# Row maxima subtracted by VectorE, and one exponential of 1024 elements per attention group

**Profile.** One profiled execution on the slowest core, in us unless ns is written; L12 is line 12 of the kernel. 1 busy time (PEld: TensorE's weight loads), 2 busy tenths in 40 slices (PEclk: granted clock), 3 DMA queues, 4 the chain that ended last, 5 costly groups with the idle time before them and its releaser, 6 DMA issues. The chain is left out here.

```text
span 25675.3 us, 345042 instructions
## 1 busy us (share of the span) xinstructions
PE 19856.8 (77%) x119756; PEld 16548.5 (64%) x119756; DVE 16496.2 (64%) x29201; ACT 11382.2 (44%) x28980; POOL 17626.2 (69%) x16423
## 2 busy tenths in 40 slices
PE   2667977688677986689677886779766896779878
PEld 1556765677656774667656775567656776567767
DVE  6677557665677656765676656775577656776552
ACT  2344434544444444544345444444445443454441
POOL 0677767777677777777677776777677776777700
PEclk9879988899878997799878998799887998889997
DMA  5736665476646665467645766466654766457766
GB/s 195 194 111 206 205 175 129 140 224 198 165 123 179 212 201 143 117 207 213 167 122 157 223 199 159 119 194 202 188 145 121 222 199 169 127 169 217 205 190 197
DMA packets 2408264, 4509.68 MB, mean 176 GB/s; under 512 B 568545, under 2 KB 1602273, under 8 KB 2258273
## 3 DMA queue, kind: packets, MB, share of 16 engines
q1 hardware_dynamic: 1881936, 3395.72, 44.2%
q0 software_dynamic: 524288, 1074.79, 16.8%
q10 hardware_dynamic: 272, 16.78, 0.2%
HBM read 2905.89 MB, written 1596.46 MB: 175 GB/s over the span
## 5 line engine op out<-in xcount | busy, mean ns | idle before, releaser
L1241 POOL DMA_INDIRECT at_G<-table,at_idxg x16384 | 17515.6, 1069 | 6124.5 <-issue 4955.5
L1279 ACT ACTIVATE at_E<-at_S,at_mx 128x64 f32<-128x64 f32 x16384 | 4057.8, 334 | 1685.5 <-DVE at_mx L1388 1677.8
L1335 PE MATMUL kc_attention<-kc_ident,at_M 128*128 128x128 f32 x16384 | 2807.7, 343 | 1975.7 <-DVE at_M L1396 1975.6
L1423 DVE SCALAR_TENSOR_TENSOR at_x<-kc_attention,kc_pb,at_x 128x256 f32<-128x256 f32 x1024 | 495.5, 484 | 5723.5 <-PE kc_attention L1360 5501.3
L1335 PEld LDWEIGHTS kc_attention<-kc_ident,at_M 128*128 128x128 f32 x16384 | 2643.5, 252 | 2148.1 <-issue 2144.7
L1326 PE MATMUL kc_attention<-at_vals,at_PT 128*128 128x68 f32 x16384 | 2337.1, 303 | 908.1 <-DVE at_S L1380 685.0
L1326 PEld LDWEIGHTS kc_attention<-at_vals,at_PT 128*128 128x128 f32 x16384 | 2271.7, 220 | 1067.8 <-issue 700.6
L1285 ACT ACTIVATE at_KM<-kc_attention,kc_headmask 128x256 f32<-128x256 f32 x4096 | 1601.9, 473 | 3053.9 <-PE kc_attention L1335 3053.7
L1396 DVE TENSOR_TENSOR at_M<-at_G,at_wtsc 128x2048 f32<-128x2048 f32 x1024 | 2343.6, 2289 | 938.8 <-DMA at_G<-table,at_idxg 935.2
L362 PE MATMUL kc_ring<-kc_wkv,tb_xn 128*128 128x256 f32 x9216 | 2264.7, 393 | 330.7 <-DVE tb_T L378 273.7
L1350 PE MATMUL kc_attention<-at_KM,at_Qm 128*128 128x256 f32 x8192 | 2223.0, 420 | 200.4 <-ACT at_KM L1285 199.9
(11 more groups left out here) (228 smaller groups left out, 29905.2 us busy)
## 6 DMA issues: line engine op xcount, KB each, us to landing
table<-tb_T SPq DMA_DIRECT2D x2304, 256.0 KB
pl_mt<-pool_matrices SPq DMA_DIRECT2D x576, 596.0 KB
at_G<-table,at_idxg POOLq DMA_INDIRECT x16384
cv_xr<-x_padded SPq DMA_DIRECT2D x288, 640.0 KB
st_x<-in_x SPq DMA_DIRECT2D x288, 512.0 KB, 9.6
tb_x<-in_x SPq DMA_DIRECT2D x288, 512.0 KB
x<-cv_x SPq DMA_DIRECT2D x288, 512.0 KB
dc_x<-x SPq DMA_DIRECT2D x576, 256.0 KB, 4.0
```

The lines of the kernel that those rows point to most:

```text
L1241: pool.indirect_dma_start(self.G[n % 2][:, i, :, :].rearrange("p a c -> p (a c)"), None, entries[i % HEADS], bass.IndirectOffsetOnAxis(ap= ...
L1279: last = act.activation(self.E[:, p, h, p2, :], self.S[:, p, h, p2, :], ACT.Exp, bias=self.mx[:, i:i + 1])
L1335: mm = pe.matmul(self.kt_ps[:, p * P:(p + 1) * P], self.M[:, corner, 0, p * 2 * HEADS:(p + 1) * 2 * HEADS, :].rearrange("p n d -> p (n d)" ...
```

**Old kernel.**

| what | value |
|---|---|
| median of 3 runs | 25644.26 us (25564.46 to 25644.92) |
| the profiled execution | 25677.09 us, span 25675.3 us |
| PE busy | 19856.8 us (77%) |
| DVE busy | 16496.2 us (64%) |
| ACT busy | 11382.2 us (44%) |
| POOL busy | 17626.2 us (69%) |
| granted TensorE clock, mean | 0.875 |

**Task.**

```python
x = x + _L0_conv_ref(_gn(x), ...)   # sampled window attention
x = x + _L1_conv_ref(_gn(x), ...)   # 3x3 convolution of rounded values
x = x + _L2_conv_ref(_gn(x), ...)   # 8x8 DCT, rounded
x = x + _L3_conv_ref(_gn(x), ...)   # pooling mixes, 1x1 convolution, strip filters
...
# in layer 0
k_sel = _grid_sample_zeros(k, grid)
v_sel = _grid_sample_zeros(v, grid)
...
dots = jnp.einsum('wnqd,wnkd->wnqk', q, kw) * SCALE
dots = dots + bias.transpose(2, 0, 1)[None]
attn = jax.nn.softmax(dots, axis=-1)
out = jnp.einsum('wnqk,wnkd->wnqd', attn, vw)
```

**Modification.** VectorE no longer negates the 16 maxima. It subtracts them from all 1024 scores per partition of the group in place, in one operation whose two inputs are both in SBUF. ScalarE then takes the exponential of the whole tile in one operation without a bias. The three places between the sixteen exponentials at which ScalarE could take up pieces of other stages go away; those pieces are taken up at the next place. The matrix products and the gathers stay as they are.

```diff
@@ ScalarE
                 act.wait_ge(self.s_ready, u + 1)
                 if u:
                     act.wait_ge(self.ptps_ready, u)
-                for i in range(4 * GP):
-                    if i and i % GP == 0:
-                        pace.upto(n + (.15, .2, .25)[i // GP - 1])
-                    p, h, p2 = i // (2 * HEADS), i // 2 % HEADS, i % 2
-                    last = act.activation(self.E[:, p, h, p2, :], self.S[:, p, h, p2, :], ACT.Exp, bias=self.mx[:, i:i + 1])
-                last.then_inc(self.e_ready, 1)
+                flat = lambda a: a[:, :, :, :, :].rearrange("p b h a k -> p (b h a k)")
+                act.activation(flat(self.E), flat(self.S), ACT.Exp).then_inc(self.e_ready, 1)
@@ VectorE
                 dve.wait_ge(self.max_ready, u + 1)
-                dve.tensor_scalar(self.mx[:, :], self.mx[:, :], -1.0, None, ALU.mult).then_inc(self.s_ready, 1)
+                rows = S[:, :, :, :, :].rearrange("p b h a k -> p (b h a) k")
+                dve.tensor_tensor(rows, rows, self.mx[:, :].rearrange("p (n a) -> p n a", a=1).broadcast_to([P, 4 * GP, Q]), ALU.subtract).then_inc(self.s_ready, 1)
```

**Predicted.** The prediction took GpSimd's issue of the gathers to bound the kernel. It added 256 us of net gather delay, almost nothing for the longer chain and nearly no ScalarE gain, giving 25900 us, between 25480 and 26300 us.

**After the run.** Run time went up by 1.9%.

The changed kernel takes 26100.07 us, median of 8 runs (26070.55 to 26159.74). The kernel before takes 25598.14 us beside it (25564.46 to 25654.19). The ratio is 1.0194, with a 95% interval of 1.018 to 1.0208; the medians are 502 us apart.

The account below looks back on a forecast made before the run.

Parts of the forecast that it names:

- GpSimd bounds the loop: GpSimd's gathers, 17515.6 us, and the issue time between them, 4955.5 us, fill 22471 us of a loop of about 23700 us.
- the longer chain adds little: VectorE's added 1.0 us per group ahead of the multiply costs little, as only 140 GpSimd waits end with the multiply.
- the subtraction blocks gathers: On GpSimd, the subtraction's two SBUF inputs delay gathers: 0.25 us net per group, 256 us over 1024 groups.
- The forecast's reason for its low figure: A gather delayed by the subtraction, 0.6 us mean per group, meets the following multiply later and may lose less there.
- The bounds: Limits set for the net delay of GpSimd's gathers by the subtraction: 0 and 1.2 us per group.
- ScalarE's gain would not show: Shorter exponentials free some 3000 us of ScalarE, 44% busy and mostly waiting; nearly none of it shows in the time.
- The way to a faster kernel that the forecast named: ScalarE's shorter exponentials let other work run ahead, removing half of GpSimd's 593.1 us of waits: 25350 us; faster 0.25.
- The single durations: Prices per operation of 1024 elements: ScalarE's exponential 1.02 us, like a copy; VectorE's subtraction 1.22 us, like the reduction.

**Why the prediction was right or wrong.**

The measured change is 502 us slower (25598.14 to 26100.07 us, ratio 1.0194). The forecast was slower, at 25900 us, within 25480 to 26300 us. The side was right, the size was about half (256 us were added), and of the two costs that it named the one set down as little is the larger. That the time came out in the range is in part luck, as the range was made for the other cost.

**The main cause is VectorE's subtraction standing ahead of the multiply of the gathered samples.** It adds 1.226 us less a negation of 0.201 us per group there. With a second reduction in its place, as long and with one SBUF input, the kernel still took 26031.98 us against 25619.16 us before, 413 us more, and GpSimd waited for the multiply for 1177.9 us in place of 593.1. With the same subtraction moved behind the normalisation of the outputs, and the exponential moved late as well, it took 25824.0 us; with the reduction there instead, 25512.49 us against 25579.17 us before. So the same length of VectorE work costs 1.6% at the one place and nothing at the other. The exponential's place is no likely part of this: TensorE's waits for the keys that ScalarE masks were 199.9 us with the change and 209.0 us with both moved late. The late place is behind both the multiply and the normalised outputs, for which TensorE also waits. The runs do not separate these two, but the waits point at the multiply: with the change TensorE's waits for it grew from 1975.6 to 2310.8 us, those for the normalised outputs only from 914.5 to 930.6 us.

**That GpSimd bounds the loop held.** It was argued from 17515.6 us of gathers and 4955.5 us of issue time. With the change its gathers took 208.6 us more, its waits for the multiply 314.3 us more and its issue time 20.8 us less, 502 us together, against a loop that grew by 514.6 us.

**That the longer chain adds little was the step that failed.** It was drawn from a count: GpSimd waited for the multiply only 140 times in 1024 groups, and 1 us more in each of these waits would be some 140 us. But the waits did not get longer, they became more: 229 with the change and 294 with the second reduction, each about 4 us as before (593.1 us in 140, 1177.9 us in 294). Of 1040 us of added VectorE work, 413 us reached the time. The forecast put this term at nothing in its sum.

**That the subtraction blocks gathers held as a mechanism, and its size was put too high for this place.** The forecast took 0.25 us per group, 256 us net. A gather that started inside the subtraction took 1.55 us in place of 0.95 and ended 0.83 us after it. In the whole trace of the changed kernel, 731 gathers started inside a subtraction and lost 344.6 us together (all above 0.955 us, the usual length, is counted as lost). The Trainium skill, SBUF — State Buffer, section "Who interferes with whom", says that a VectorE instruction with two SBUF inputs contends with a GpSimd instruction that reads SBUF, and that a tensor_reduce never does. The trace agrees on both: the gather reads its indices from SBUF and is held by the subtraction, while one that started inside the reduction took 0.95 us. The rows given for that second half of the claim did not show a reduction, but it holds: of the 845 gathers that started inside a reduction in the kernel before, none took over 60 ns more than the usual 0.955 us. In the time, at the place of the change, subtraction against reduction is 1.0194 against 1.0159, about 90 us, and the intervals overlap (1.018 to 1.0208, 1.0127 to 1.0191), so this difference is not clear of the noise. The gathers differ by 322.7 us there (17724.2 and 17401.5 us), but a GpSimd that is delayed waits less for the multiply: 907.4 against 1177.9 us, which gives 270.5 us back. Late in the step less is given back: 425.5 us of gathers, and only 171.7 us less waiting (355.1 against 526.8 us), so the subtraction costs 1.0% there (1.0067 against 0.9971). The forecast's reason for its low figure was that a delayed gather loses less in the multiply behind it. The traces do not bear it out: the gathers that started inside the multiply lost 1251.0 us before and 1099.9 us with the change, but only 1066.2 us with the second reduction, where no subtraction delays any. What swallowed the delay was less waiting. The bounds did not fit the range either: 1.2 us per group is 1229 us, and the stated 26300 us leaves room for only some 0.64 us per group.

**That ScalarE's gain would not show held.** With ScalarE's part alone the kernel took 25596.93 us against 25619.16 us, ratio 0.9988 (0.9973 to 1.0003). Its exponentials took 2976 us less, and it waited 2389 us more for TensorE's keys. The way to a faster kernel that the forecast named, at 25350 us, was ScalarE letting the rest run ahead. The same run speaks against it, as GpSimd's waits did not fall (593.1 us before, 597.4 us there).

**The single durations held.** One exponential of 1024 elements was priced at 1.02 us by a copy of that size and took 1.056 us; the subtraction was priced at 1.22 us and took 1.226 us. One sum was misread: sixteen exponentials of 334 ns in each of 1024 groups are 5472 us, not 4057.8 us. The 4057.8 us are the time in which at least one of them ran, as neighbours overlap. Nothing else hangs on it. The Trainium skill, ScalarE: Activation LUTs, section "What ACT_TABLE_LOAD costs", gives an operation with immediate scale and bias 186 ns and 0.833 ns per element, and a bias read from a tensor some 93 ns on top. By that, 1024 elements are estimated at 1039 ns and 64 at 239 ns, or 333 ns with the bias; the traces have 1056, 241 and 334 ns.

**What to carry to other kernels.**

Before work is moved from an engine with room to another, look at where it lands in the order of that engine: here 1 us of VectorE work per group ahead of the operation that frees the gather buffers cost 413 us over 1024 groups, and the same microsecond late in the step, where VectorE waits for TensorE anyway, cost nothing. The number of waits before a change is no bound on what a longer chain costs, as more steps come to wait. Where GpSimd issues gathers nearly all the time, count on each VectorE operation with two SBUF inputs to hold back a gather that starts inside it, and check whether GpSimd's waits would have swallowed it.

**What the runs showed that was not expected.**

- Waiting and blocking hide each other. Against a reduction in its place, the subtraction costs 1.0% late in the step, where GpSimd waits seldom (355.1 us of waits), and about 0.35%, not clear of the noise, ahead of the multiply, where it waits often (907.4 us).
- A kernel with 1.0 us more VectorE work per group was faster than before (0.9971, 0.9958 to 0.9983), with the second reduction where VectorE had waited for TensorE. VectorE's wait ahead of the output sum fell from 5501.3 to 4608.6 us there. The removed negation ahead of the multiply, 0.201 us per group, may be what made it faster; this was not tried alone.
- The bias read from a tensor, not only the count of operations, made the sixteen exponentials dear: without it 16384 of them took 2540.0 us in place of 4057.8 us. With the subtraction in the kernel, the time with these sixteen (26108.68 us) and with the single exponential (26100.07 us) is the same within the noise.
- A gather that starts right after the multiply does can escape it. In the kernel before, 46 of the 47 gathers that started in the first 50 ns of a multiply took their usual time. All 872 that started later in one were held, and ended 0.83 us after it in the median.
